# Shared down product of the token stages in a high part and a rest

### What is the reference?

```python
x = x + 0.5 * ffn(layernorm(x))
x = x + attention(layernorm(x))
x = x + 0.5 * ffn(layernorm(x))

def ffn(x):                       # 8192 tokens, 256 wide
    ...                           # router, top 2 of 16 experts
    sh_hidden = silu(x @ sh_gate.T) * (x @ sh_up.T)    # 256 wide
    return out + sh_hidden @ sh_down.T
```

### What does the change do?

The shared down weights are stored as a high part and a rest, split once by GpSimd from a raw copy. The gated product is made in place of the silu; ScalarE copies its high part into a new tile over the third part of the working buffer, and VectorE subtracts to get the rest, which is stored over two attention buffers. The down product becomes three products for each tile and half. The high part and the rest have one buffer each (the product had two), so the copy waits for the down product of the pair before. A few setup tiles move to other storage.

```diff
         ed = sb("expert_down", [P, NE, D])
         sg_h = sb("shared_gate_up_high", [P, 2, KC, SH], F32R)
         sg_l = sb("shared_gate_up_low", [P, 2, KC, SH], F32R)
-        sd = sb("shared_down", [P, SH // P, D])
+        sd_h = sb("shared_down_high", [P, SH // P, D], F32R)
+        sd_l = sb("shared_down_low", [P, SH // P, D], F32R)
         rw_hl = sb("router_high_low", [P, KC, 2 * NE], F32R)
         rw_h, rw_l = rw_hl[:, :, 0:NE], rw_hl[:, :, NE:2 * NE]
         rb = sb("router_bias", [P, NE])
...
         last_x = xn[:, 0:2]
         xt_h = sb("rows_transposed_high", [P, 2, KC, 2 * P], F32R)
         xt_l = sb("rows_transposed_low", [P, 2, KC, 2 * P], F32R)
+        work_at = (nc.sbuf_base + 31) // 32 * 32
         work = sb("hidden_work", [P, 3, 2, 2 * P])
         th, hid, ht = work[:, 0], work[:, 1], work[:, 2]
...
         vc = sb("compressed_values", [P, H // 2, 2, HD])
         sumc = sb("ones_by_compressed_head", [P, 2, HD])
         hc = sb("compress_hidden", [P, CTX])
-        hm = sb("compress_hidden_sums", [P, CK])
         iota_i = hc[:, 0:P].bitcast(I32)
         page_i = hc[:, P:P + 1].bitcast(I32)
         token_i = hc[:, P + NE:P + 2 * NE].bitcast(I32)
-        cm = sb("compressed_transposed", [P, KC, 2, CK])
-        rw = cm[:, :, 0, 0:NE]
+        cm = hc.rearrange("p (k m c) -> p k m c", k=KC, m=2)
+        rw = flat(xa_sixth[:])[:, 0:KC * NE].rearrange("p (k e) -> p k e", k=KC)
+        sd_raw = xa_fifth
+        sh_h = over("shared_hidden_high", [P, 2, 2 * P], work_at + 4096, F32R)
+        sh_l = [flat(a[:]) for a in (kc_h, kc_l)]
         mx = sb("score_maxima", [P, 2, P])
         mt = sb("score_maxima_transposed", [P, 2 * P], F32R)
...
         gu_pe = signal("shared_gate_up_multiplied", 2)
         gu_tanh = signal("shared_tanh", 2)
         gu_hid = signal("shared_hidden", 2)
+        gu_high = signal("shared_hidden_high_split", 2)
+        gu_low = signal("shared_hidden_low_split")
+        shared_down_split = signal("shared_down_split", 1, 0)
         dn_pe = signal("shared_down_multiplied")
         t_out = signal("token_sums_ready")
         route = signal("route_steps", 1, 0)
...
                 sp.dma_start(raw[:, m, :, :], w.rearrange("(k p) h -> p k h", p=P)).then_inc(raw_in[m].sem, 16)
             sp.dma_start(rw, rw_t.rearrange("(k p) e -> p k e", p=P)).then_inc(weights_in.sem, 16)
             sp.dma_start(rb[:], rbias.rearrange("(a e) -> a e", a=1).broadcast_to([P, NE])).then_inc(weights_in.sem, 16)
-            sp.dma_start(sd[:], shd_t.rearrange("(k p) d -> p k d", p=P)).then_inc(weights_in.sem, 16)
+            sp.dma_start(sd_raw[:], shd_t.rearrange("(k p) d -> p k d", p=P)).then_inc(weights_in.sem, 16)
             for dst, src in ((wk_s, wk), (wv_s, wv), (wo_s, wo), (w1_s, w1)):
                 sp.dma_start(dst[:], src.rearrange("(k p) n -> p k n", p=P)).then_inc(attn_in.sem, 16)
...
                 gp.tensor_copy(hi, raw[:, k % 4]).then_inc(raw_split.sem, 1)
                 gp.wait_ge(raw_split.sem, raw_split.done(k, 1))
                 gp.tensor_tensor(lo, raw[:, k % 4], hi.bitcast(F32), ALU.subtract).then_inc(raw_split.sem, 1)
+                if k == 1:
+                    gp.tensor_copy(sd_h[:], sd_raw[:]).then_inc(shared_down_split.sem, 1)
+                    gp.wait_ge(shared_down_split.sem, 1)
+                    gp.tensor_tensor(sd_l[:], sd_raw[:], sd_h[:].bitcast(F32), ALU.subtract)\
+                        .then_inc(shared_down_split.sem, 1)
             def results_stored(layer, b):
...
                 def tanh(i):
                     g = ph["t"] + i
+                    act.wait_ge(gu_low.sem, gu_low.freed(g, 1))
                     for h in range(SH // P):
                         act.wait_ge(gu_pe.sem, gu_pe.done(g, h + 1))
                         act.activation(th[:, h], bank[2 + h][:, 0:2 * P], ACT.Silu).then_inc(gu_tanh.sem, 1)
+
+                def gated_high(i):
+                    g = ph["t"] + i
+                    act.wait_ge(dn_pe.sem, dn_pe.freed(g, 1))
+                    for h in range(SH // P):
+                        act.wait_ge(gu_hid.sem, gu_hid.done(g, h + 1))
+                        act.activation(sh_h[:, h], th[:, h], ACT.Copy).then_inc(gu_high.sem, 1)
                 if not ph["chained"] and not ph["joined"]:
                     apply(ph, 0)
...
                         high(ph["next"], 0)
                     if i:
                         tanh(i - 1)
+                        gated_high(i - 1)
                     if i + 2 < PB:
                         apply(ph, i + 2)
                     if i >= PB - 1 and ph["next"]:
...
                     g = ph["t"] + i
                     for h in range(SH // P):
                         dve.wait_ge(gu_tanh.sem, gu_tanh.done(g, h + 1))
-                        dve.wait_ge(dn_pe.sem, dn_pe.freed(g, 2))
-                        dve.tensor_tensor(work[:, 1 + i % 2, h], th[:, h], bank[2 + h][:, 2 * P:4 * P], ALU.mult)\
+                        dve.tensor_tensor(th[:, h], th[:, h], bank[2 + h][:, 2 * P:4 * P], ALU.mult)\
                             .then_inc(gu_hid.sem, 1)
+
+                def gated_low(i):
+
+                    g = ph["t"] + i
+                    for h in range(SH // P):
+                        dve.wait_ge(gu_high.sem, gu_high.done(g, h + 1))
+                        ins = dve.tensor_tensor(sh_l[h], th[:, h], sh_h[:, h].bitcast(F32), ALU.subtract)
+                    ins.then_inc(gu_low.sem, 1)
                 def sums(i, s):
...
                         bias(i - 1, (i - 1) % NS)
                     if i >= 2:
                         sums(i - 2, (i - 2) % NS)
+                    if 1 <= i <= PB:
+                        gated_low(i - 1)
                     if 1 <= i <= PB:
                         choose(i - 1, (i - 1) % NS)
                     if i < len(ph["last"]):
...
                 def down_(i, s):
                     g = ph["t"] + i
-                    pe.wait_ge(gu_hid.sem, gu_hid.done(g))
+                    if ph["n"] == 0 and i == 0:
+                        pe.wait_ge(shared_down_split.sem, 2)
+                    pe.wait_ge(gu_low.sem, gu_low.done(g))
                     pe.wait_ge(t_out.sem, t_out.freed(g, 2))
                     for t in range(2):
                         for h in range(SH // P):
-                            m = pe.matmul(bank[6 + s % 2][:, t * D:(t + 1) * D], work[:, 1 + i % 2, h, t * P:(t + 1) * P],
-                                          sd[:, h, :], start=h == 0, stop=h == SH // P - 1)
+                            m = three(bank[6 + s % 2][:, t * D:(t + 1) * D], sh_h[:, h, t * P:(t + 1) * P],
+                                      sh_l[h][:, t * P:(t + 1) * P], sd_h[:, h, :], sd_l[:, h, :],
+                                      h == 0, h == SH // P - 1)
                     m.then_inc(dn_pe.sem, 1)
                 listed_late = phases[ph["n"] - 1]["hosts"] if ph["chained"] else None
```

More of the change, by code:

```diff
@@ L133, in signal, with over @@
             return Signal(ctx.enter_context(nc.semaphore(name)), per, head)
+        def over(name, shape, offset, dt=F32):
+            return nc.alloc_sbuf_tensor_at(name, shape, dt, offset=offset)
         norm_d = nc.dram_tensor("normalised_by_token", [B * S, D], F32).ap()
@@ L251, in macaron_kernel @@
         cmask = flat(logits[:])[:, 0:P]
+        hm = flat(logits[:])[:, 0:CK]
         top = sb("top_values", [P, TB, 8])
@@ L848, in _ @@
         def _(act):
-            for sig in (ln_rows, tr_high, gu_tanh, e_high, e_tanh, e_out, a_high, a_qh, a_mt, x_exp, s_xf, s_kh, s_va,
+            for sig in (ln_rows, tr_high, gu_tanh, gu_high, e_high, e_tanh, e_out, a_high, a_qh, a_mt, x_exp, s_xf, s_kh, s_va,
                         s_hc, s_cm, s_ckh, s_vc, s_exp):
@@ L1082, in _ @@
         def _(dve):
-            for sig in (ln_stats, ln_small, tr_low, logits_dve, chosen, last_out, gu_hid, t_out, e_low, e_hid, e_ht, c_out, a_low,
+            for sig in (ln_stats, ln_small, tr_low, logits_dve, chosen, last_out, gu_hid, gu_low, t_out, e_low, e_hid, e_ht, c_out, a_low,
                         a_ql, a_den, a_norm, a_out, x_mx, s_kl, s_hm, s_ckl, s_mx):
```

### Where does the old version spend its time?

One profiled execution on the slowest core, in us unless ns is written; L12 is line 12 of the kernel. 1 busy time (PEld: TensorE's weight loads), 2 busy tenths in 40 slices (PEclk: granted clock), 3 DMA queues, 4 the chain that ended last, 5 costly groups with the idle time before them and its releaser, 6 DMA issues.

```text
span 1639.0 us, 35694 instructions
## 1 busy us (share of the span) xinstructions
PE 1393.5 (85%) x11398; PEld 1189.8 (73%) x11398; DVE 1075.0 (66%) x3464; ACT 616.5 (38%) x1254; POOL 782.1 (48%) x968
## 2 busy tenths in 40 slices
PE   3989898999998898988978898879988978899650
PEld 2888888899997666956677566869965658799640
DVE  4587685764445787687766788566467977764433
ACT  2333242444444444244322443224444432344220
POOL 4428548566665410042027300775655535556746
PEclk9989899999999999999989999999999989999885
DMA  3653233567567312332124212235673447566765
GB/s 116 187 167 114 87 98 118 167 163 177 174 176 183 88 49 79 116 104 59 59 78 126 63 52 66 71 117 162 173 193 98 144 152 233 166 157 186 201 192 166
DMA packets 175246, 216.15 MB, mean 132 GB/s; under 512 B 18800, under 2 KB 156144, under 8 KB 175088
## 3 DMA queue, kind: packets, MB, share of 16 engines
q0 software_dynamic: 28416, 77.63, 19.6%
q1 hardware_dynamic: 100976, 92.32, 17.6%
q10 hardware_dynamic: 45696, 44.05, 7.8%
HBM read 119.56 MB, written 94.37 MB: 131 GB/s over the span
## 4 chain that ended last, share of the span: by engine, by line
PE 57%; DVE 22%; issue 7%; POOL 7%; ACT 3%; DMA 3%; ACTq 0%; PEldq 0%; DVEq 0%; POOLq 0%; SPq 0%; PEld 0%
PE bank L1668 8%; PE bank L1827 8%; PE bank L1651 8%; PE bank L1669 7%; PE bank L1670 7%; PE bank L1733 4%; PE bank L2095 3%; DVE bn_stats L1238 2%; DVE score_maxima L1530 2%; PE bank L1921 2%; POOL expert_gate_up_high L787 2%; DVE score_maxima L1585 2%; PE bank L1710 1%; PE bank L1712 1%; POOL rows_and_results L806 1%
## 5 line engine op out<-in xcount | busy, mean ns | idle before, releaser
L806 POOL DMA_INDIRECT rows_and_results<-normalised_by_token,rows_of_slots x336 | 319.8, 952 | 187.3 <-PE bank L1651 124.2
L748 POOL DMA_INDIRECT gathered_results<-slot_results,slot x160 | 154.0, 963 | 296.4 <-DVE combined_rows L1491 199.7
L1423 DVE TENSOR_TENSOR rows_transposed_low<-bank,rows_transposed_high 128x512 fp32r<-128x512 f32 x168 | 115.9, 690 | 214.6 <-ACT rows_transposed_high L926 214.4
L1668 PE MATMUL bank<-expert_gate_up_high,rows_transposed_high 128*128 x672 | 206.1, 307 | 36.0 <-DVE rows_transposed_low L1423 34.6
L1669 PE MATMUL bank<-expert_gate_up_low,rows_transposed_high 128*128 x672 | 191.0, 284 | 0.0
L1670 PE MATMUL bank<-expert_gate_up_high,rows_transposed_low 128*128 x672 | 190.7, 284 | 0.0
L1827 PE MATMUL bank<-expert_down,hidden_work 128*128 x672 | 179.4, 390 | 1.6 <-DVE hidden_work L1439 1.3
L1668 PE MATMUL bank<-rows_transposed_high,shared_gate_up_high 128*128 128x256 f32 x512 | 161.0, 314 | 1.1 <-DVE hidden_work L1153 0.9
L821 POOL TENSOR_SCALAR keys_high<-iota,place_in_page_of_choice 128x128 fp32r<-128x128 f32 x74 | 44.7, 604 | 242.6 <-issue 172.9
L1668 PEld LDWEIGHTS bank<-expert_gate_up_high,rows_transposed_high 128*128 128x128 f32 x672 | 129.4, 193 | 41.4 <-issue 41.1
L1669 PE MATMUL bank<-rows_transposed_low,shared_gate_up_high 128*128 128x256 f32 x512 | 154.3, 301 | 0.0
(11 more groups left out here) (278 smaller groups left out, 3603.5 us busy)
## 6 DMA issues: line engine op xcount, KB each, us to landing
slot_results<-rows_and_results ACTq DMA_DIRECT2D x168, 256.0 KB
partial_sums<-rows_and_results SPq DMA_DIRECT2D x96, 256.0 KB, 2.2
rows_and_results<-partial_sums SPq DMA_DIRECT2D x72, 256.0 KB, 3.6
normalised_by_token<-normalised_rows SPq DMA_DIRECT2D x64, 256.0 KB, 3.2
rows_and_results<-in_L_attn_hidden_states SPq DMA_DIRECT2D x32, 256.0 KB, 3.3
rows_and_results<-normalised_by_token,rows_of_slots POOLq DMA_INDIRECT x336
normalised_rows<-partial_sums SPq DMA_DIRECT2D x16, 256.0 KB, 3.4
out<-normalised_rows SPq DMA_DIRECT2D x16, 256.0 KB, 3.2
```

The costliest lines, as they stand in the source:

```text
L748: gp.indirect_dma_start(into[:, t, k, :], None, ys[part], bass.IndirectOffsetOnAxis(ap=slot[:, b, k, 2 * i + t:2 * i + t + 1], axis=0))\
L806: gp.indirect_dma_start(rows[:, i % NS, t, :], None, norm_d[0:(part["batches"][-1] + 1) * S], bass.IndirectOffsetOnAxis(ap=listed[:, page: ...
L1423: dve.tensor_tensor(flat(xt_l[:, k]), bank[k][:], flat(xt_h[:, k]).bitcast(F32), ALU.subtract)\
L1668: pe.matmul(out_, lh, rh, start=first, stop=False)
```

### How long did it take before?

| | before |
|---|---|
| median of three runs | 1639.48 us (1636.54 to 1647.63) |
| profiled execution, its own time | 1640.7 us |
| span of the profile | 1639.0 us |
| TensorE busy | 1393.5 us (85%) |
| VectorE busy | 1075.0 us (66%) |
| ScalarE busy | 616.5 us (38%) |
| GpSimd busy | 782.1 us (48%) |
| down line L1733, TensorE | 512 records, 120.9 us busy |
| mean granted TensorE clock | 0.944 of full |

### What did the forecast say?

The prediction took TensorE to set the pace of the token stages. 17 us saved, less 6 us where VectorE leads and 6 us at phase ends, gave about -5 us: 1634 us, range 1616 to 1648.

### Did it help?

Run time went up by 1.6%.

The changed kernel took 1671.2 us (median of four runs, 1669.62 to 1674.09) beside 1640.15 us before (four runs, 1636.54 to 1647.63): 1.0162 times as long, 95% interval 1.0120 to 1.0204. Forecast was 1634 us.

The account below looks back on a forecast made before the run.

Parts of the forecast that it names:

- charged 12 us: Added copies and subtractions: about 6 us where VectorE leads the chain, about 6 us at the ends of phases.
- about 0.4 us shorter: Down product on TensorE: twelve products at 0.12 us, about 1.4 us, replace 1.73 us, saving about 0.4 us a pair.
- save 17 us: Token stages: two thirds of the 64 pairs bound by TensorE, about 17 us saved of 26 us at most.
- a third of the pairs at 0.3 us net: Layer norm and routing, where VectorE leads: its added 0.8 us counts in part, about 6 us in all.
- a hole of 1.4 us: Ends of the eight phases: second down product waits for copy and subtraction; partly hidden, charged 0.8 us each, about 6 us.
- The ScalarE copies: Mid-phase: two copies, each like the 0.38 us activation, lie under the next pair's gate and up products.
- The split of the down weights on GpSimd: Ahead of the first down product: the split falls there and costs about nothing.
- The strongest way to slower: Phase-end holes in full and VectorE's 0.8 us leading most pairs: loses 17 us and 16 more, 1655 us; no separate chance.

Follow-up runs that it names:

- fill in chosen waits: Changed kernel without copies and subtractions, plus unread bf16 products before list-turning matmuls and transposes awaiting a layer norm, first layer's chained token phases: 1641.3 us, 0.9986 of before.

### Why was the prediction wrong?

The main cause of the measured outcome is the work that the split adds outside TensorE, and what it holds up. The forecast charged 12 us for it, and it cost 29. With the three products alone, without copies and subtractions, the kernel took 1642.5 us beside 1642.2 us before; the change took 1671.2 us. Of these 29 us (27 by the ratios to before, since the two were timed beside different runs of it) the two VectorE subtractions a pair account for 22 (1664.4 us with them and no copies; 19 by the ratios), ScalarE's copies and their waits for 8 (1650.9 us with them and no subtractions). With the split kept and the plain float32 product put back it was 1684.6 us, 42 us over before.

Part of this cost comes as a lower granted clock of TensorE: its mean was 0.941 before, 0.932 with the products alone and 0.927 with the change. Among 19 runs of before, 0.010 less goes with about 11 us more. By that line, drawn a little beyond its own runs (0.933 to 0.947), about 15 of the change's 31 us go with the clock, an estimate.

Point by point. A step is the time from one pair's sum on VectorE to the next pair's; 59 of them have no other stage in between.

- A pair's down product was to become about 0.4 us shorter: right. Steps that TensorE leads went from 5.80 to 5.42 us, twelve records 0.11 to 0.12 us apart (1.36 us) in place of one float32 product of 1.73 us. The forecast's own working, 12 x 0.12 = 1.44 against 1.73 us, gives 0.3 us, so part of the fit is rounding.
- This was to save 17 us, on two thirds of the pairs: wrong, 0 us measured with the products alone (0.9998 of before, 0.9966 to 1.0030). 33 of 59 steps are shorter by 0.2 to 0.5 us, in sum 11.4 us rather than 17. The clock took that back: its median over the runs fell from 0.941 to 0.932, while runs at the same clock (0.933 to 0.937) were about 10 us faster than before's. With about 28 us of unread TensorE work put in place of the saved time the clock was 0.9435 and the time the same, 1644.1 us. The forecast took TensorE's clock as given. It isn't lost in every setting: with copies and subtractions in place the same shorter products did save 13 us (1684.6 to 1671.2 us).
- In the middle of phases the added work was to hide under the next pair's products, except in a third of the pairs at 0.3 us net, 6 us in all: this is the step that failed worst. Set against products alone, the profiled change loses 25.5 us in the 51 steps that don't end a phase. Behind a layer norm the two subtractions came in full, 0.66 to 0.68 us in six of the seven openings of phases 2 to 8. Eleven steps grew by more than 0.8 us, 21.4 us in sum, and in four of these, 12.6 us, the granted clock was 0.64 to 0.81 instead of 1.00.
- At the ends of phases a hole of 1.4 us was forecast between the last two down products, 0.8 us after cover and 6 us in all: right in mechanism and near in size. At the end of the second phase TensorE stands 0.98 us, and the step is 3.89 us instead of 3.18. The eight such steps grew by 0.40 to 1.40 us over before, 6.0 us in sum (7.2 us over products alone), all at clock 1.00.
- The ScalarE copies were taken to hide under the next pair's products. They do where TensorE leads. But the copy waits for VectorE's gated product, and the normalisation of a later pair stands behind it in ScalarE's order. After a layer norm the transposes waited 3.17 us in the changed kernel and 1.48 us in the one with subtractions and no copies. With the copies alone they waited 2.47 us and with neither 0.80 us, and the step took 10.03 us instead of 5.41, with the clock then at 0.66 instead of 1.00. The forecast priced the copy by its length and not by what queues behind it.
- The split of the down weights on GpSimd was to cost about nothing. The first pair's sum came at 44.46 us with products alone and at 43.52 us before: 0.9 us, once, read from one execution of each.
- The strongest way to slower was named as VectorE leading most pairs, 1655 us. VectorE doesn't lead most pairs: 25 of 59 steps are still 0.2 to 0.5 us shorter in the change. The direction was right and the size too small, since it left out ScalarE's order and the clock.

One smaller addition lies in the new operand. The gated product read one operand from PSUM; the subtraction reads two from SBUF. Some of these records are long while GpSimd is at work. Timeline after, VectorE, then GpSimd:

```profile
67.15 0.70 DVE L1185 TENSOR_TENSOR compressed_keys_high<-hidden_work,shared_hidden_high 128x256 fp32r<-128x256 f32 x1
67.77 1.51 DVE L1185 TENSOR_TENSOR compressed_keys_low<-hidden_work,shared_hidden_high 128x256 fp32r<-128x256 f32 x1
```

```profile
66.96 0.61 POOL L746 CAST expert_gate_up_high<-raw_weights 128x512 fp32r<-128x512 f32 x1 [1.47 <-DMA raw_weights<-in_L_ffn_up_proj]
67.65 1.35 POOL L748 TENSOR_TENSOR expert_gate_up_low<-raw_weights,expert_gate_up_high 128x512 fp32r<-128x512 f32 x1
```

A subtraction of 0.42 us took 1.51 us while GpSimd's 1.35 us subtraction ran. The Trainium skill, "SBUF — State Buffer", section "SBUF: two separate sides", says that a VectorE operation with two SBUF inputs and a GpSimd operation that reads SBUF lock each other out of a shared port for a whole instruction; by that rule the trace agrees. What all such stalls cost together wasn't isolated.

### What carries over to other kernels?

Price an added operation by what stands behind it in its engine's order, not by its own length: here two 0.36 us copies ahead of the normalisation held TensorE 1.7 us longer, and the clock fell behind that wait, and 0.67 us of subtractions came in full in the steps behind a layer norm. Splitting an operand for cheaper TensorE passes pays only where TensorE is the last to finish; count those steps one by one, since 85% busy hid that just 33 of 59 got shorter. And where the granted clock already falls at times, don't book saved TensorE time as saved time before a run with only that part has shown it.

### What did the runs show that was not expected?

Less TensorE work can lower its clock enough to cancel the saving. Three kernels that differ only in this work, ten runs each: products alone at a mean clock of 0.932 and 1642.5 us, the same with four unread products a pair at 0.9435 and 1644.1 us, the same with fill in chosen waits at 0.9435 and 1641.3 us; before stood at 0.941. The Trainium skill, "TensorE: Matmul & The Clock Gate", section "What's actually happening", puts it as "the default state is throttled, and activity releases the throttle"; the mean clocks of these three kernels, lower with less work and higher with more, agree. Work isn't all: with the split kept and the plain float32 product put back TensorE had no less to do than before, and its mean clock was 0.9335.

The clock didn't need long idle stretches to fall. In the opening of the fifth token phase of the run with products alone TensorE was busy 7.80 of 7.80 us at a mean clock of 0.62. Here are the 7 us up to the fall, which came 0.9 us ahead of the step's start, and the same stretch of before (length, busy times of TensorE, its weight loads, VectorE, ScalarE and GpSimd, then the granted clock):

```profile
664.00:671.00 7.00, 5.19 (x44) 4.76 (x43) 4.83 (x26) 2.17 (x6) 0.00 (x0) 1.00 0.22 76
```

```profile
661.10:668.10 7.00, 5.56 (x40) 4.76 (x39) 4.83 (x26) 2.18 (x6) 0.00 (x0) 1.00 0.23 76
```

TensorE was busy for 5.19 us with products alone and for 5.56 us in before, where the clock then stayed at 1.00. That fits less work, lower clock. But with the four unread products a pair it was busy for 5.25 us in this stretch and the clock fell all the same, to 0.61 in the step, while with fill in chosen waits it was busy for 5.29 us and the clock stayed. What decides whether a given step falls stays open.
